# A transformer block with routed experts on one core: maxima started earlier, experts placed on GpSimd, divisions paired, a new bank order

### What does this kernel compute?

```python
xn = _layernorm(x)
# attention, 16 heads of 8 values
q, k, v = split(xn @ Wqkv.T + bqkv)
att = softmax(q @ k.T / sqrt(8)) @ v
att = att @ Wo.T + bo
# 8 experts, the best 2 of each row
gate = softmax(xn @ gate_w + gate_b); vals, idx = top_k(gate, 2)
h = gelu(xn @ w1 + b1); h = gelu(h @ w2 + b2); y = h @ w3 + b3
out = x + att + sum(vals * y[idx])
```

### Which lines change?

- The stage of the experts moves from behind batch 5 to behind batch 6, and the paces of the scatters and gathers follow.
- Batch 5's projections are made ahead of the maxima of batch 0. All six routing steps of VectorE lie among those maxima, and the ranking matmuls come behind two of the last nine projections.
- Eight maxima tiles of batch 1 are made between the last seven projections; batch 0's units 0 to 11 carry 56 tiles in place of 64.
- The maxima of batch 0 are written and read back before batch 2's split rows are written. GpSimd splits batch 2 behind the routing.
- The placing of the experts, the search for spare slots and that for each tile's expert move from VectorE to one function `place` on GpSimd, in unit 2 of batch 0. VectorE keeps the whole-number division by the slot size, in unit 7.
- The first four maxima tiles of a batch from batch 2 on alternate between two banks, beginning with bank 1.
- Divisions of two output chunks are made at once, by one reciprocal and one product.
- The transposes of the maxima and the output projection are cut into quarters of 32 columns.

```diff
-MOE0, MOE1, PER = 5, 6, 72
+MOE0, MOE1, PER = 6, 7, 72
...
-        first_parts = [parts, parts, blocks(4, SPLITS).bitcast(BF16).rearrange("p (s i t) -> p s i t", s=2, i=SPLITS)]
+        first_parts = [parts, parts, blocks(13, SPLITS).bitcast(BF16).rearrange("p (s i t) -> p s i t", s=2, i=SPLITS)]
...
-            quads_of("turn", 8, 12)
+            quads_of("turn", 8, 12) + project(5)
         BESIDE_MAX = quads_of("turn", 12, 16) + quads_of("gates", 2, 4) + quads_of("logits", 2, 4)
         EARLY = len(BESIDE_MAX)
-        BESIDE_MAX = BESIDE_MAX + sum([project(g) for g in range(5, 13)], [])
+        BESIDE_MAX = BESIDE_MAX + sum([project(g) for g in range(6, 13)], [])
         BEHIND_MAX = sum([project(g) for g in range(13, NB)], [])
         RUN_UP = AHEAD_OF_MAX + BESIDE_MAX + BEHIND_MAX
 
-        ROUTED = (4, 9, 10, 12, 14)
-        RANKED_BEHIND = ("v", 14)
-        ACT_ROUTING = (RUN_UP.index(("v", 7)), RUN_UP.index(RANKED_BEHIND))
+        ROUTED = (4, 6, 8, 10, 12, 14)
+        ACT_ROUTING = (RUN_UP.index(("v", 6)), len(AHEAD_OF_MAX + BESIDE_MAX) + 1)
...
+        BEHIND_TILES = 8
+        FIRST = (5, 5, 4, 5, 5, 4, 5, 5, 4, 5, 5, 4)
         STEADY = (4, 3, 3, 4, 3, 5, 4, 5, 4, 5, 4, 4)
-        NEXT = (2, 5, 5, 4)
+        NEXT = (2, 4, 5, 5)
...
-                g, first, counts, at = b + 1, LEAD if b else 0, STEADY if b else FIRST, u
+                g, first, counts, at = b + 1, LEAD if b else BEHIND_TILES, STEADY if b else FIRST, u
...
-            if g >= 2 and i < NEXT[0]:
-                return i % 2
+            if g >= 2 and i < QUAD:
+                return 1 - i % 2
...
-        PACE = 9
+        PACE = 8
 
         def scatter_unit(t):
-            return 2 + 70 * t // TILES
+            return 8 + 76 * t // TILES
 
         def spare_unit(k):
-            return 72 + k // 2
+            return 84 + k // 2
...
-            write_rows(2, 1, 0, first_parts[2])
...
             write_max(0, 0)
             read_max(0, 0)
+            write_rows(2, 1, 0, first_parts[2])
...
-                in_tile, total = wide[0:2]
+
+            def place():
+
+                in_tile, total, tmp = wide[0], wide[1], wide[1]
                 pool.wait_ge(s_ranked, 3)
 
                 a, b_, n = wide[2], wide[3], 1
@@ -604,17 +608,46 @@
                     link(pool.tensor_scalar(b_[:, 0:n * NE], a[:, 0:n * NE], 1.0, 0.0, ALU.mult, ALU.add))
                     link(pool.tensor_tensor(b_[:, n * NE:], a[:, n * NE:], a[:, :-n * NE], ALU.add))
                     a, b_, n = b_, a, 2 * n
+                pool.tensor_scalar(count, a[:, (TILES - 1) * NE:], 1.0, 0.0, ALU.mult, ALU.add).then_inc(s_count, 1)
                 link(pool.tensor_tensor(rank, a, total, ALU.subtract))
                 link(pool.tensor_tensor(rank, rank, in_tile, ALU.add))
-                pool.wait_ge(s_base, 1)
+
+                tiles = sums[:, 0, 0:NE]
+                pool.wait_ge(s_tiles, 1)
+                pool.wait_ge(s_count, 1)
+                link(pool.tensor_scalar(sums[:, 0, NE:2 * NE], tiles, 1.0, 0.0, ALU.mult, ALU.add))
+                link(pool.tensor_scalar(sums[:, 1, NE:2 * NE], count, 1.0, 0.0, ALU.mult, ALU.add))
+                p, r, n = NE, 2 * NE, 1
+                while n < NE:
+                    link(pool.tensor_scalar(sums[:, :, r:r + n], sums[:, :, p:p + n], 1.0, 0.0, ALU.mult, ALU.add))
+                    link(pool.tensor_tensor(sums[:, :, r + n:r + NE], sums[:, :, p + n:p + NE],
+                                            sums[:, :, p:p + NE - n], ALU.add))
+                    p, r, n = r, (r % (3 * NE)) + NE, 2 * n
+                link(pool.tensor_scalar(end, sums[:, 0, p:p + NE], 1.0, 0.0, ALU.mult, ALU.add))
+                link(pool.tensor_tensor(base, end, tiles, ALU.subtract))
+                link(pool.tensor_scalar(base, base, float(SLOT), 0.0, ALU.mult, ALU.add))
                 link(pool.tensor_tensor(v3(rank), v3(rank), per_e(base), ALU.add))
                 for k in range(2):
                     link(pool.tensor_tensor(tmp, picks[k], rank, ALU.mult))
                     over_experts(col[4 + k], v3(tmp))
-                    ins = pool.tensor_scalar(slots[:, k, :], col[4 + k], 1.0, 0.0, ALU.mult, ALU.add)
-                    if k == 0:
-                        link(ins)
-                ins.then_inc(s_slots, 1)
+                    link(pool.tensor_scalar(slots[:, k, :], col[4 + k], 1.0, 0.0, ALU.mult, ALU.add))
+
+                link(pool.tensor_tensor(first_spare, sums[:, 1, p:p + NE], count, ALU.subtract))
+                link(pool.tensor_tensor(first_spare, base, first_spare, ALU.subtract))
+                j, at = spare_j[:, 0:SPARE], xT[1][:, 3 * NE:3 * NE + SPARE]
+                for e in range(NE):
+                    mark = spare_marks[:, e * SPARE:(e + 1) * SPARE]
+                    link(pool.tensor_scalar(mark, j, first_spare[:, e:e + 1], count[:, e:e + 1], ALU.is_ge, ALU.mult))
+                    link(pool.tensor_tensor(at, at if e else j, mark, ALU.add))
+                link(pool.tensor_scalar(spare[:, :], at, 1.0, 0.0, ALU.mult, ALU.add))
+
+                marks, n = wide[1], ETILES
+                for e in range(NE - 1):
+                    dst = marks[:, n:2 * n] if e else marks[:, 0:n]
+                    link(pool.tensor_scalar(dst, iota_s[:, :], end[:, e:e + 1], 1.0, ALU.is_ge, ALU.mult))
+                    if e:
+                        link(pool.tensor_tensor(marks[:, 0:n], marks[:, 0:n], dst, ALU.add))
+                pool.tensor_scalar(etile[:, :], marks[:, 0:n], 1.0, 0.0, ALU.mult, ALU.add).then_inc(s_etile, 1)
...
-            for g in range(1, 3):
-                split(g, first_f[g], first_parts[g])
+            split(1, first_f[1], first_parts[1])
             pool.wait_ge(s_vp, 3)
             blank(1)
+            route()
             pool.wait_ge(s_ones, 2)
+            split(2, first_f[2], first_parts[2])
 
             def body(b, i, par, moe):
-                if not moe and b == 0:
-                    route()
-                    pool.wait_ge(s_slots, 1)
+                if b == 0:
...
                     if u == 2 and has_next(b):
                         place_v(b + 1)
+                        if b == 0:
+                            place()
...
+                    if b == 0 and u == 0:
+                        act.wait_ge(s_part, 8 * 3)
                     if b == 0 and u == 1:
                         rows_written(act, 1)
+                        act.wait_ge(s_park_qk[2], 16 * 4)
+                    if b == 0 and u == 3:
                         rows_written(act, 2)
...
+            def turn_quarters(dst, rows, ident, width=P):
+
+                for n in range(width // 32):
+                    mm = pe.transpose(dst[32 * n:32 * (n + 1), :], rows[:, 32 * n:32 * (n + 1)], ident,
+                                      tile_position=(0, 32 * n))
+                return mm
...
-                        mm = pe.transpose(psMT[0:SPLITS * HEADS, c * P:(c + 1) * P], mparts[:, c, :], ident_b[:, :])
+                        mm = turn_quarters(psMT[0:2 * 32, c * P:(c + 1) * P], mparts[:, c, :], ident_b[:, :], 2 * 32)
...
-                        mm = pe.matmul(out_bank(b)[:, c * P:(c + 1) * P], attT[:, c * P:(c + 1) * P], wo_s[:, :],
-                                       start=True, stop=True)
+                        mm = quarters(out_bank(b)[:, c * P:(c + 1) * P], attT[:, c * P:(c + 1) * P], wo_s[:, :])
...
+            for kind, g in BEHIND_MAX[:2]:
+                run_up(kind, g)
             step("max_turn", None, -1, 1)
-            for kind, g in BEHIND_MAX:
+
+            pe.wait_ge(s_cst, 1)
+            pe.wait_ge(s_pick, 1)
+            pe.wait_ge(s_lread, NB // 4)
+            for i, m in enumerate((tri_b, ones_b)):
+                mm = pe.matmul(psS[:, i, :], m, pair_b, start=True, stop=True)
+            mm.then_inc(s_rank, 1)
+            for n, (kind, g) in enumerate(BEHIND_MAX[2:]):
                 run_up(kind, g)
-                if (kind, g) == RANKED_BEHIND:
-
-                    pe.wait_ge(s_cst, 1)
-                    pe.wait_ge(s_pick, 1)
-                    pe.wait_ge(s_lread, NB // 4)
-                    for i, m in enumerate((tri_b, ones_b)):
-                        mm = pe.matmul(psS[:, i, :], m, pair_b, start=True, stop=True)
-                    mm.then_inc(s_rank, 1)
+                max_tiles(1, BEHIND_TILES * n // 7, BEHIND_TILES * (n + 1) // 7)
...
-                    dve.wait_ge(s_outt, CH * b + (c // 2 * 2 + 2 if has_next(b) else c + 1))
-
-                    dve.reciprocal(rden[:, c, :], src[:, :, HD]).then_inc(s_rd, 1)
+                    first = c
+                    if has_next(b):
+                        if c % 2 == 0:
+                            return
+                        src = psX[:, :].rearrange("p (c h e) -> p c h e", c=2, e=SECOND)
+                        first = c - 1
+                    else:
+                        src = src[:, None, :, :]
```

(66 more changed lines are left out.)

### Where does the old version spend its time?

The page is one execution under the profiler, slowest core; times in us unless marked ns, Lnnn a source line. Parts: engine busy times, 40 slices in busy tenths (PEclk is TensorE's granted clock), DMA queues, the critical chain, the costliest instruction groups (busy, mean ns, idle before and its releaser), DMA issues.

```text
span 1156.2 us, 30616 instructions
## 1 busy us (share of the span) xinstructions
PE 1094.6 (95%) x12514; PEld 581.9 (50%) x12514; DVE 817.8 (71%) x1611; ACT 706.7 (61%) x928; POOL 533.1 (46%) x637
## 2 busy tenths in 40 slices
PE   3898899989999999999999999999999999999997
PEld 2434233333443458899988974434344343443432
DVE  7887999989999952222222239899998999999920
ACT  2534566656677654444444456677766776667686
POOL 2332887785778400000000008567676765764523
PEclk9899899989999999999999999999999999999998
DMA  5786336536375767778888752736537365364110
GB/s 169 239 288 233 100 97 207 171 108 199 79 231 158 211 191 224 234 234 234 229 229 234 232 156 72 205 82 208 169 94 219 108 189 159 101 197 96 42 34 20
DMA packets 134832, 193.14 MB, mean 167 GB/s; under 512 B 13718, under 2 KB 107766, under 8 KB 134646
## 3 DMA queue, kind: packets, MB, share of 16 engines
q1 hardware_dynamic: 125990, 173.35, 50.5%
q0 software_dynamic: 8704, 17.84, 5.3%
HBM read 118.69 MB, written 72.35 MB: 165 GB/s over the span
## 4 chain that ended last, share of the span: by engine, by line
PE 83%; DVE 12%; ACT 2%; DMA 1%; issue 1%; SPq 1%; ACTq 0%
PE psS L881 17%; PE psV L918 17%; PE psM L881 14%; PE psS L992 11%; DVE mx L1162 7%; PE psS L1005 5%; PE psS L981 5%; PE psX L881 5%; DVE xn L1154 2%; PE psX L950 2%; PE psX L958 1%; PE psS L973 1%; ACT probs L852 1%; DVE stats L1135 1%; PE psV L1034 1%
## 5 line engine op out<-in xcount | busy, mean ns | idle before, releaser
L852 ACT ACTIVATE probs<-psS 128x1024 f32<-128x1024 f32 x512 | 503.4, 1022 | 217.2 <-PE psS L881 215.9
L1162 DVE TENSOR_REDUCE mx<-psM 128x1 f32<-128x512 f32 x758 | 493.8, 684 | 38.9 <-PE psM L881 31.6
L881 PE MATMUL psS<-qstack,kstack 75*32 75x512 bf16 x4096 | 312.8, 382 | 2.0 <-ACT probs L852 1.7
L881 PE MATMUL psM<-kstack,qstack 72*32 72x512 bf16 x3032 | 282.6, 385 | 26.6 <-DVE mx L1162 21.3
L656 POOL DMA_INDIRECT w_e<-slot_outs,slots x128 | 121.9, 953 | 364.2 <-ACT probs L852 335.9
L918 PE MATMUL psV<-probs,v_s 128*32 128x512 f32 x2048 | 266.6, 596 | 0.6 <-ACT probs L852 0.6
L1162 DVE TENSOR_REDUCE mx<-psX 128x1 f32<-128x512 f32 x266 | 182.0, 684 | 16.6 <-PE psX L881 13.4
L881 PEld LDWEIGHTS psM<-kstack,qstack 72*32 72x32 bf16 x3032 | 80.7, 95 | 213.5 <-DVE mx L1162 135.5
L881 PEld LDWEIGHTS psS<-qstack,kstack 75*32 75x32 bf16 x4096 | 101.9, 97 | 107.7 <-ACT probs L852 14.6
L992 PE MATMUL psS<-h,w_e 128*128 128x256 f32 x576 | 148.1, 380 | 0.6 <-ACT h L787 0.6
L1216 DVE TENSOR_TENSOR ys<-psS,w_e 128x256 f32<-128x256 f32 x72 | 30.6, 425 | 159.5 <-PE psS L1005 159.5
(11 more groups left out here) (176 smaller groups left out, 804.0 us busy)
## 6 DMA issues: line engine op xcount, KB each, us to landing
w_e<-in_wall SPq DMA_DIRECT2D x72, 578.0 KB, 4.1
stack_rows<-parts SPq DMA_DIRECT2D x90, 384.0 KB
qstack<-stack_rows SPq DMA_DIRECT2D x64, 288.0 KB
kstack<-stack_rows SPq DMA_DIRECT2D x64, 288.0 KB
xs<-slot_rows SPq DMA_DIRECT2D x72, 128.0 KB, 3.9
slot_outs<-ys SPq DMA_DIRECT2D x72, 128.0 KB, 4.0
qk_f<-qk_rows SPq DMA_DIRECT2D x13, 512.0 KB
xn<-in_x SPq DMA_DIRECT2D x8, 512.0 KB, 5.8
```

The costliest lines, as they stand in the source:

```text
L852: act.activation(probs[:, u % CH, 2 * half:2 * half + 2, :], psS[:, 2 * half:2 * half + 2, :], ACT.Exp, scale=SCALE).then_inc(s_exp, 1)
L881: mm = pe.matmul(dst[32 * n:32 * (n + 1), :], lhsT[:, 32 * n:32 * (n + 1)], rhs, start=True, stop=True, tile_position=(0, 32 * n))
L1162: dve.reduce_max(mx[:, i % CH, col:col + 1], max_banks[max_bank(g, i)], AX.X).then_inc(s_mx, 1)
```

### What were the times without the change?

| what | value |
| --- | --- |
| time before, median of 3 runs (lowest, highest) | 1161.08 us (1158.84, 1162.13) |
| the profiled execution's own time | 1158.09 us |
| its span | 1156.2 us |
| TensorE (PE) busy | 1094.6 us, 95% |
| VectorE (DVE) busy | 817.8 us, 71% |
| ScalarE (ACT) busy | 706.7 us, 61% |
| GpSimd (POOL) busy | 533.1 us, 46% |
| chain that ended last | PE 83%, DVE 12%, ACT 2% |
| DVE reductions of maxima (L1162) from psM, from psX | 493.8 us, 182.0 us |

### What happened to the run time?

Change in run time: -1.2%.

| | before | after |
| --- | --- | --- |
| median of 4 runs (lowest, highest), us | 1160.14 (1158.84, 1162.13) | 1146.14 (1144.86, 1149.14) |
| ratio, 95% interval | | 0.9882 (0.9856 to 0.9907) |
| span of the profiled execution, us | 1156.2 | 1144.1 |

What follows compares the result with a forecast made beforehand. It took VectorE, then its stream of maxima, to bound the transition into batch 0, and TensorE the steady batches. Terms 10 + 2 + 2 - 2 = 12 us took 1161.1 to 1149 us, range 1141 to 1157.

Steps and rivals of the forecast that it cites:

- bank order and paired divisions can give about 0.1 us a batch, 2 us in all: Steady batches, TensorE busy 48.96 of 50 us: bank order and paired divisions give about 0.1 us each, 2 us in all.
- About 10 us, at the end of batch 0: Transition into batch 0: placing off VectorE and eight early maxima tiles gain 12.3 - 1.7, about 10 us.
- I take 2 us for those: Batch 0: GpSimd's slower placing, VectorE's wait for its count at unit 7, ScalarE possibly held at unit 3; 2 us lost.
- Worth about 2 us: Batches 1 and 2: searches for spares and experts leave VectorE, removing a suspected disturbance around them; about 2 us gained.
- 8 x 0.60 = 4.8 us: Transition into batch 0: VectorE reduces eight maxima tiles inside its wait for the ranks, 0.60 us each, 4.8 us.

### Why the time was foreseen and its sources were not

The forecast was 1149 us, 12 us less; measured were 1146.14 us, 14.0 us less (ratio 0.9882, 0.9856 to 0.9907). The total was right, but its terms were not. In what follows a batch is worked in 16 units, and a step is the time from the start of one unit's product with v on TensorE to the next.

**The main cause of the gain** is the shorter steady batch, 46.55 us in place of 47.30. Two edits make it: the first maxima tile of a batch no longer goes into the PSUM bank that the tile before it has just filled, with one tile moved from unit 13 to unit 15, and the output projection runs as matmuls of 32 columns. With both put back and everything else of the change kept, a batch took 47.35 us and the kernel 1158.23 us (ratio to the kernel before 0.9982, 0.9959 to 1.0004). With the banks and tile counts alone put back it took 1153.27 us (46.87 us a batch), with the projection alone 1151.5 us (46.81 us a batch); the ratio of the last, 0.9883 to 0.9946, overlaps that of the changed kernel.

**The step that failed: "bank order and paired divisions can give about 0.1 us a batch, 2 us in all".** It was read from TensorE's busy time, 48.96 of 50 us, as if only the idle 1 us could be won. That number is nearly the same after the change (48.78), while a batch takes 0.75 us less, some 10 us in all. What counted was one step of the timeline: TensorE stood 0.83 us before the first tile of each next batch, waiting for VectorE's reduction out of the same bank, and the step took 3.60 us against 2.87 after. With only the order of the two banks reversed it went back to 3.60 us and a batch to 46.84 us; the kernel took 1150.5 us, a ratio (0.9875 to 0.9944) that overlaps that of the changed kernel. The quarters of the projection were not in the sum at all; they are worth 0.33 us of a step in each batch (3.80 against 3.47 us), and that step went back to 3.80 us with the undivided projection while the divisions stayed paired. The steps into units 14 and 15 gave 0.53 us back. The paired divisions show at most the 0.08 us of the step into unit 4 (3.38 against 3.30); they were not run alone.

**"About 10 us, at the end of batch 0": right in size, and then lost.** Batch 0's last product was done 8.5 us earlier, 167.46 against 175.97 us, although ScalarE waited 4.65 us for a transfer in unit 1 and TensorE ran at half clock for a while behind that (granted clock 0.50 over 124 to 128 us). Then batch 1 stood in its unit 4: two of its steps took 17.48 and 4.16 us where 3.47 and 2.60 are usual, 15.6 us in all. VectorE waited 14.27 us to overwrite batch 0's rows until GpSimd had scattered them.

**"I take 2 us for those" was the most undersized term.** The placing was seen to take some 30 us of GpSimd inside batch 0, but only its effects on the count and on batch 2's rows were priced, not what waits for the scatters behind it. The placing took GpSimd 44.0 us (126.4 to 170.4 us). It began its prefix sums only at 126.4 us, though the ranks were there at 102.5 us, since the placing stands behind v of batch 1 in its program and v came late behind other transfers; it waited 5.92 us for VectorE's count; it then searched spares and experts for 14.8 us (155.6 to 170.4 us) and split batch 3 for 8 us before the first scatter at 178.70 us. With that search moved into batch 1 the first scatter went out at 161.85 us, the wait fell to 1.80 us, and the kernel took 1130.93 us (ratio 0.9749, 0.9722 to 0.9776). So the gain expected at the start was there, and the late scatters cost some 15 us, more than all of it.

**"Worth about 2 us" for the searches taken off VectorE: undersized.** In batch 2 of the kernel before, the steps into units 8 and 9 took 7.43 and 4.54 us, against 2.60 and 2.93 usually, and in batch 1 one step 3.50 for 2.60: 6.4 + 0.9 = 7.3 us. The two steps hold an idle time of TensorE and a slow stretch behind it. In the kernel before:

```profile
248.68 1.22 PE L881 MATMUL psM<-kstack,qstack 72*32 72x512 bf16 x8 [2.84 <-DVE mx L1162]
```

Its granted clock was 0.77 over 245 to 260 us, and 0.50, the lower level of 1.2 GHz, over 250 to 255 us. The forecast priced all this by the mean clock of a stretch of 50 us. None of the runs with the searches off VectorE has the long steps; the searches were not put back alone.

**The balance.** At its first product of batch 3 the changed kernel led by 1.6 us (278.10 against 279.73 us). That is -8.5 at the end of batch 0, -7.3 for the searches, +15.2 for the stall (17.48 and 4.16 us where the kernel before took 3.80 and 2.60) and some -1.0 for the shorter steps of batches 1 and 2. From there to the end it gained 10.5 us, of 12.1 in the two profiles. The forecast had 10 + 2 - 2 = 10 us for the first part and 2 for the second. It hit the total by luck: two errors, each above 8 us, were opposite.

**"8 x 0.60 = 4.8 us" for the eight tiles: hardly seen where it was put.** Without them batch 0 ended only 1.6 us later, since both kernels wait in unit 1 until 119.3 to 119.4 us for the same parked projection. The kernel without them took 1150.82 us, some 4 us more than with them; the trace places only about 1.1 us of that ahead of the stall's end, the rest is unexplained, and the intervals of the two kernels overlap.

### What carries over to other kernels?

A busy share near 98% does not say that nothing can be won: compare the steps between equal instructions of a repeating stage, and look at each step that is longer than its neighbours, above all where two stages meet and may take the same bank. Work that is moved to an idle engine delays all that stands behind it in that engine's program, so ask what the first output behind it releases, and put searches whose results are needed late behind it.

### What was not expected of the hardware?

- Weights of 128 columns behind matmuls in 32-column tiles were loaded only 0.31 us after those had begun, with TensorE's load path idle for 0.64 us; quarters of 32 columns were loaded from the moment the tile ahead began, and 1.40 us became 1.09 us, though four times as many instructions ran. The Trainium skill, TensorE: Matmul & The Clock Gate, "Step-by-step: what each phase is for", says that weight loads are pulled ahead of running matmuls where row groups don't conflict or the background buffer is the target; that sentence does not tell the two cases apart, and the trace does.
- The step into unit 13 takes 2.24 to 3.49 us after the change, where it took a steady 3.06 before. In a batch with a long one a VectorE operation that reads two SBUF tiles and usually takes 0.23 us took 1.35 us, while GpSimd ran a sum beside it. Timeline after, around 905 us:

```profile
905.69 1.28 POOL L712 TENSOR_TENSOR w_e<-w_e 128x512 f32<-128x512 f32 x1
905.70 1.35 DVE L1215 SCALAR_TENSOR_TENSOR mr<-mx,mparts 128x64 f32<-128x64 f32 x1
```

  The Trainium skill, SBUF — State Buffer, "SBUF: two separate sides", says that a GpSimd operation that reads SBUF and a VectorE operation with two SBUF inputs take one pair of ports as an exclusive lock for a whole instruction, whichever starts first; the two rows agree, GpSimd's starting 0.01 us ahead and both ending within 0.1 us of each other. That the new pace of the gathers puts combining sums beside this step is an argument; the pace was not run by itself.
- After the 14 us stall the granted clock stayed low for a while (0.87 over 195.5 to 210 us, a mean of the full 2.4 GHz and the lower 1.2 GHz, behind 13.68 us in which TensorE stood), and the steps behind it differed from kernel to kernel: 4.16 and 2.93 us here, 5.12, 5.55 and 3.64 us with the banks put back, where 2.60, 2.93 and 2.60 are usual. A stall's price is thus not the same each time, by some 4.6 us between these two.
